# Own-token terms added by GpSimd, layer-0 ratios turned once, layer 1 gated by channel, the head put in a new order

## The edit

Both own-token terms are added into the scan buffers by GpSimd (`add_den`, `add_num`) in place of TensorE's 256 matmuls; the reciprocal and the ratio are formed by channel in SBUF, into `eu`. Layer 0's four ratios are turned to tokens by TensorE (`turn_ratio`) and gated from PSUM; layer 1's ratios stay by channel, its tanh is turned instead (`to_channels`) and gated by channel (`gate1`), straight into `xf`. The maxima of the layer-0 weights are spread over the partitions by a transpose and a matmul in place of GpSimd's reduction. Work changes engines at the start: `own(0)`, `own(1)` and `key_values(1)` go to GpSimd, `arguments(3)` to VectorE. The order of the head is rewritten on every engine; the order from unit 1 on stays.

```diff
+        def ratio_psum(b):
+            return psum[:, (0, 1, 2, 1)[b]].rearrange("p (t c) -> p t c", c=C)
...
             def own(n):
                 l, b = PAIR[n]
                 pool.wait_ge(exp_ready, 3 * b + 2 + l)
-                pool.wait_ge(num_ps, n - 1)
-                nc.gpsimd.tensor_tensor(euv[:, n % 2], eu[l][:, b], kt[:, b], ALU.mult).then_inc(own_pool, 1)
+                if n >= 2:
+                    pool.wait_ge(num_added, n - 1)
+                nc.gpsimd.tensor_tensor(euv[:, n % 2], eu[l][:, b], kt[:, b], ALU.mult).then_inc(own_ready, 1)
+
+            def add_den(n):
+                l, b = PAIR[n]
+                m = sums[:, n % SCANS, :, 1]
+                pool.wait_ge(scans_done, n + 1)
+                pool.wait_ge(exp_ready, 3 * b + 2 + l)
+                nc.gpsimd.tensor_tensor(m, m, eu[l][:, b], ALU.add).then_inc(den_added, 1)
+
+            def add_num(n):
+                m = sums[:, n % SCANS, :, 0]
+                pool.wait_ge(scans_done, n + 1)
+                pool.wait_ge(own_ready, n + 1)
+                nc.gpsimd.tensor_tensor(m, m, euv[:, n % 2], ALU.add).then_inc(num_added, 1)
 
...
+            bias_row_low()
+            add_bias(3)
+            own(0)
+            key_values(1)
+            own(1)
+            key_values(2)
+            key_values(3)
             add_bias(0)
+            add_bias(1)
+            add_den(0)
+            add_num(0)
             add_bias(2)
-            add_bias(3)
-            add_bias(1)
-            bias_row_low()
+            own(2)
+            add_den(1)
+            add_num(1)
+            add_den(2)
+            own(3)
+            add_den(3)
+            add_num(2)
+            add_num(3)
+            row_scales(0)
+            own(4)
             w_low(0, 0)
+            row_scales(1)
             w_low(0, 1)
-            weights_max()
-            own(2)
+            add_num(4)
             w_low(0, 2)
-            row_scales(0)
-            key_values(2)
-            row_scales(1)
-            own(3)
-            arguments(3)
-            own(4)
             hidden_scale(0)
             hidden_scale(1)
+            add_den(4)
+            own(5)
+            add_den(5)
+            hidden_scale(2)
+            own(6)
             w_low(0, 3)
-            hidden_scale(2)
-            key_values(3)
-            own(5)
             hidden_scale(3)
+            add_num(5)
             row_scales(2)
-            own(6)
             own(7)
+            add_den(6)
+            add_num(6)
+            add_num(7)
+            add_den(7)
             row_scales(3)
             hidden_scale(4)
...
-                act.wait_ge(den_ps, n + 1)
-                if n < 2:
-                    act.wait_ge(own_ready, n + 1)
-                else:
-                    act.wait_ge(own_pool, n - 1)
-                nc.scalar.activation(e, psum[:, den_bank(n)], ACT.Relu, bias=denmin[:, 0:1]).then_inc(seed_step, 1)
+                act.wait_ge(den_added, n + 1)
+                act.wait_ge(own_ready, n + 1)
+                nc.scalar.activation(eu[l][:, b], sums[:, n % SCANS, :, 1], ACT.Relu, bias=denmin[:, 0:1]).then_inc(seed_step, 1)
...
-            def x_high(c):
-                act.wait_ge(xt_ps, CK + c + 1)
-                nc.scalar.copy(xt_hi[B][:, c], psum[:, xt_bank(1, c)]).then_inc(x_split, 1)
-
-            def x_copy(c):
-                act.wait_ge(xlo_ready, CK + c + 1)
-                nc.scalar.copy(xf[B][:, c], psum[:, xt_bank(1, c)]).then_inc(x_ready, 2)
+                    nc.scalar.activation(dst[:, c], src, ACT.Identity,
+                                         bias=col(COL_BT, (d - 1) * CK + c),
+                                         scale=col(COL_G, (d - 1) * CK + c)).then_inc(x_ready, 1)
+
+            def x_high(g, c):
+                act.wait_ge(gate1_done, CK * g + c + 1)
+                nc.scalar.copy(xt_hi[g][:, c], xf[g][:, c]).then_inc(x_ready, 2)
 
...
             nc.scalar.preload_act_table_set("natural_log_exp_and_others")
             seed(0)
-            scale(1)
-            w_high(0, 2)
-            scale(2)
-            w_high(0, 3)
+            scale(3)
+            seed(1)
             w0_integers(0)
-            seed(1)
             w0_integers(1)
-            exps(2)
             seed(2)
+            seed(3)
+            scale(4)
             turned_x(0)
+            scale(5)
             gelu0(0)
             turned_x(1)
-            scale(3)
+            w_high(0, 2)
             gelu0(1)
             quantise(0)
-            scale(4)
             gelu0(2)
+            quantise(1)
             turned(0)
-            exps(3)
-            quantise(1)
+            w_high(0, 3)
+            gelu0(3)
             quantise(2)
+            turned(1)
             tanh1(0)
-            gelu0(3)
-            nc.scalar.preload_act_table_set("natural_log_exp_and_others")
-            seed(3)
-            turned(1)
             quantise(3)
             turned(2)
-            scale(5)
+            nc.scalar.preload_act_table_set("natural_log_exp_and_others")
             seed(4)
+            scale(6)
+            seed(5)
+            turned(3)
+            scale(7)
             tanh1(1)
             tanh1(2)
-            scale(6)
-            turned(3)
-            nc.scalar.preload_act_table_set("natural_log_exp_and_others")
-            seed(5)
             tanh1(3)
-            turned_x(2)
             nc.scalar.preload_act_table_set("natural_log_exp_and_others")
             seed(6)
+            turned_x(2)
+            x_high(0, 0)
+            x_high(0, 1)
+            seed(7)
             gelu0(4)
+            gelu(0, 0)
             turned_x(3)
-            scale(7)
+            h_high(0, 0)
+            gelu(0, 1)
+            quantise(4)
+            gelu(0, 2)
...
-                    dve.wait_ge(num_ps, n - SCANS + 1)
+                    dve.wait_ge(ratio_ready, n - SCANS + 1)
...
-            def ratio_parts(n):
+            def reciprocals(n):
                 l, b = PAIR[n]
-                g, ts = b // BPG, slice(b % BPG * BTT, (b % BPG + 1) * BTT)
-                e = eu[l][:, b].rearrange("p c t -> p (c t)")
-                return b, xn[g][:, ts].rearrange("p t c -> p (t c)"), e
-
-            def reciprocals(n):
-                b, dst, e = ratio_parts(n)
+                e, den = eu[l][:, b], sums[:, n % SCANS, :, 1]
                 dve.wait_ge(r0_ready, n + 1)
-                nc.vector.scalar_tensor_tensor(dst, psum[:, den_bank(n)], DEN_MIN, e, ALU.max, ALU.mult).then_inc(den_taken, 1)
+                nc.vector.scalar_tensor_tensor(den, den, DEN_MIN, e, ALU.max, ALU.mult).then_inc(den_taken, 1)
                 dve.wait_ge(den_taken, n + 1)
-                nc.vector.scalar_tensor_tensor(dst, dst, 2.0, e, ALU.subtract, ALU.mult).then_inc(rec_ready, 1)
+                nc.vector.scalar_tensor_tensor(den, den, 2.0, e, ALU.subtract, ALU.mult).then_inc(rec_ready, 1)
 
             def make_ratio(n):
-                b, dst, e = ratio_parts(n)
-                dve.wait_ge(num_ps, n + 1)
+                l, b = PAIR[n]
+                dve.wait_ge(num_added, n + 1)
                 dve.wait_ge(rec_ready, n + 1)
-                nc.vector.scalar_tensor_tensor(dst, psum[:, num_bank(n)], ofac[:, b:b + 1], dst, ALU.mult, ALU.mult).then_inc(ratio_ready, 1)
+                nc.vector.scalar_tensor_tensor(eu[l][:, b], sums[:, n % SCANS, :, 0], ofac[:, b:b + 1], sums[:, n % SCANS, :, 1],
+                                               ALU.mult, ALU.mult).then_inc(ratio_ready, 1)
 
...
-            def gate_and_quantise(b):
+            def gate0(b):
                 g, bb = divmod(b, BPG)
                 dve.wait_ge(tanh0_ready, b + 1)
-                dve.wait_ge(ratio_ready, PAIR.index((0, b)) + 1)
-                dve.wait_ge(wrec_ready, 1)
+                dve.wait_ge(ratio_ps, b + 1)
+                ts = slice(bb * BTT, (bb + 1) * BTT)
+                tg = slice(b * BTT, (b + 1) * BTT)
+                nc.vector.scalar_tensor_tensor(xn[g][:, ts], th[:, tg], 1.0, ratio_psum(b), ALU.add, ALU.mult).then_inc(gated, 1)
+                dve.wait_ge(gated, b + 1)
+                step(nc.vector.tensor_reduce(amx[g][:, ts], xn[g][:, ts], AX_X, ALU.max, apply_absolute_value=True))
+                nc.vector.reciprocal(arx[g][:, ts], amx[g][:, ts]).then_inc(arx_ready, 1)
+
+            def quantise_x(b):
+                g, bb = divmod(b, BPG)
+                dve.wait_ge(arx_ready, b + 1)
                 if g == B:
                     dve.wait_ge(qxt_ps, bb + 1)
                 ts = slice(bb * BTT, (bb + 1) * BTT)
-                tg = slice(b * BTT, (b + 1) * BTT)
-                step(nc.vector.scalar_tensor_tensor(xn[g][:, ts], th[:, tg], 1.0, xn[g][:, ts], ALU.add, ALU.mult))
-                step(nc.vector.tensor_reduce(amx[g][:, ts], xn[g][:, ts], AX_X, ALU.max, apply_absolute_value=True))
-                nc.vector.reciprocal(arx[g][:, ts], amx[g][:, ts]).then_inc(arx_ready, 1)
```

(303 more changed lines are left out.)

38 lines of the change are left out of this document (12 added, 26 removed).

## The computation

```python
def bi_wkv(r, k, v, w, u, time_emb):
    tf = sigmoid(sum(time_emb))
    decay = exp(-exp(w)) * (0.5 + 0.5 * tf)
    ek = exp(minimum(k, 30)); ekv = ek * v
    nf, df = scan(a * decay + ekv), scan(b * decay + ek)      # forward over tokens
    nb, db = the same, backward
    euk = exp(minimum(u + k, 30))
    num = nf + nb - ekv + euk * v
    den = df + db - ek + euk
    return sigmoid(r) * num / maximum(den, 1e-8) * (0.8 + 0.2 * tf)

x = x + ffn0(bi_wkv(x, k, k, w0, u0, cond))  # absmax per row, 256 -> 1024 (gelu) -> 256, 8-bit
z = bi_wkv(x, k, k, w1, u1, cond)
for i in range(6):
    z = gelu(z @ W1[i].T + B1[i]) @ W2[i].T + B2[i] + z   # 256 -> 1024 -> 256
    if i < 5: z = layernorm(z) * g[i] + b[i]
x = x + z
```

## Baseline

| | before |
|---|---|
| median of the runs | 410.14 us |
| the profiled execution, time / span | 409.18 us / 407.4 us |
| TensorE busy (matmul) | 358.6 us, 88% |
| VectorE busy | 284.3 us, 70% |
| ScalarE busy | 270.4 us, 66% |
| GpSimd busy | 45.3 us, 11% |
| mean granted TensorE clock | 0.957 |

### Its profile

One profiled execution on the slowest core, in us unless ns is written; L12 is line 12 of the kernel. 1 busy time (PEld: TensorE's weight loads), 2 busy tenths in 40 slices (PEclk: granted clock), 3 DMA queues, 4 the chain that ended last, 5 costly groups with the idle time before them and its releaser, 6 DMA issues.

```text
span 407.4 us, 5165 instructions
## 1 busy us (share of the span) xinstructions
PE 358.6 (88%) x1800; PEld 288.8 (71%) x1800; DVE 284.3 (70%) x612; ACT 270.4 (66%) x383; POOL 45.3 (11%) x59
## 2 busy tenths in 40 slices
PE   0057789768999997899999999999999999999994
PEld 0057327664678885788888888888888888888883
DVE  4999996999844593675948667594866768584423
ACT  4777479898899676375666848565683846566441
POOL 1642981141100000000000000000000000000000
PEclk9998556899999999999999999999999999999999
DMA  7730101000000002311030111102011110000101
GB/s 232 315 103 0 51 2 51 2 1 1 2 2 0 2 6 97 105 51 51 2 99 5 54 51 53 51 5 100 1 54 51 51 53 0 0 2 1 53 0 52
DMA packets 7488, 18.48 MB, mean 45 GB/s; under 512 B 803, under 2 KB 4131, under 8 KB 7206
## 3 DMA queue, kind: packets, MB, share of 16 engines
q1 hardware_dynamic: 7168, 17.96, 13.1%
q10 hardware_dynamic: 294, 0.19, 0.3%
HBM read 17.10 MB, written 1.05 MB: 45 GB/s over the span
## 4 chain that ended last, share of the span: by engine, by line
PE 68%; DVE 19%; ACT 4%; issue 3%; DMA 3%; POOL 1%; DVEq 0%; SPq 0%; ACTq 0%; POOLq 0%
PE psum L1104 30%; PE psum L1084 29%; DVE sums L661 4%; PE psum L1115 2%; PE psum L1128 2%; PE psum L1037 2%; DVE sums L645 2%; DVE sums L646 2%; PE psum L1038 1%; DMA kt<-k_ch_dram 1%; DMA stage<-w_dram 1%; PE psum L1058 1%; DVE small L695 1%; ACT pre L426 1%; DVE xn L681 1%
## 5 line engine op out<-in xcount | busy, mean ns | idle before, releaser
L456 ACT ACTIVATE gs<-psum,cols 128x512 f32<-128x512 f32 x96 | 66.0, 689 | 90.0 <-PE psum L1084 89.7
L1104 PE MATMUL psum<-h_hi,w2s 128*128 128x512 f32 x384 | 118.8, 391 | 4.1 <-DVE h_lo L779 4.1
L1084 PE MATMUL psum<-xt_hi,w1s 128*128 128x512 f32 x384 | 120.7, 395 | 0.2 <-ACT gs L456 0.2
L779 DVE TENSOR_TENSOR h_lo<-gs,h_hi 128x512 fp32r<-128x512 f32 x96 | 65.9, 688 | 47.1 <-ACT h_hi L464 45.9
L1104 PEld LDWEIGHTS psum<-h_hi,w2s 128*128 128x128 f32 x384 | 71.6, 188 | 19.5 <-DVE h_lo L779 5.0
L1084 PEld LDWEIGHTS psum<-xt_hi,w1s 128*128 128x128 f32 x384 | 70.2, 188 | 13.6 <-ACT gs L456 0.3
L1084 PE MATMUL psum<-xt_lo,w1s 128*128 128x512 f32 x192 | 74.9, 390 | 0.0
L1104 PE MATMUL psum<-h_lo,w2s 128*128 128x512 f32 x192 | 74.8, 389 | 0.0
L464 ACT CAST h_hi<-gs 128x512 fp32r<-128x512 f32 x96 | 59.4, 622 | 2.9
L1084 PEld LDWEIGHTS psum<-xt_lo,w1s 128*128 128x128 f32 x192 | 36.0, 188 | 7.6
L1104 PEld LDWEIGHTS psum<-h_lo,w2s 128*128 128x128 f32 x192 | 36.0, 188 | 7.5
(11 more groups left out here) (123 smaller groups left out, 454.3 us busy)
## 6 DMA issues: line engine op xcount, KB each, us to landing
stage<-w_dram SPq DMA_DIRECT2D x24, 512.0 KB, 3.7
w0raw<-w_dram SPq DMA_DIRECT2D x2, 1024.0 KB, 11.4
kt<-k_ch_dram SPq DMA_DIRECT2D x4, 256.0 KB, 6.0
x_tok<-x_tok_dram SPq DMA_DIRECT2D x1, 1024.0 KB, 8.9
out_dram<-xn SPq DMA_DIRECT2D x8, 128.0 KB, 1.8
condb<-cond_dram ACTq DMA_DIRECT2D x1, 128.0 KB, 5.6
b02b<-b_dram SPq DMA_DIRECT2D x1, 128.0 KB, 8.7
cols<-cols_dram ACTq DMA_DIRECT2D x1, 44.0 KB, 2.8
```

The costliest lines, as they stand in the source:

```text
L456: nc.scalar.activation(gs[:, n % RING], psum[:, n % 2], ACT.Gelu, bias=col(COL_B1, (u // 2) * HK + m)).then_inc(g_ready, 1)
L779: nc.vector.tensor_tensor(h_lo[:, n % RING], gs[:, n % RING], h_hi[:, n % RING].bitcast(F32), ALU.subtract).then_inc(hlo_ready, 1)
L1084: mm = nc.tensor.matmul(psum[:, n % 2], w1s[i % 2][:, c, part, m * P:(m + 1) * P], x[g][:, c], start=(c == 0 and part == 0 and x is xt_hi) ...
L1104: mm = nc.tensor.matmul(psum[:, y_bank(g) + c], w2s[i % 2][:, k, part, c * P:(c + 1) * P], h[:, n % RING], start=(k == 0 and part == 0 and ...
```

## A guess before measuring

VectorE was taken to bound the head, TensorE everything from the first layer-1 matmul; 102.4 + 300.3 + 3.8 - 3 gave a span of 403.5 us, the time some 2.5 us above: 406 us, range 398 to 415.

## On the chip

The kernel now needs 0.98% more time.

| | before | changed |
|---|---|---|
| median | 410.2 us (407.6 to 413.6, 20 runs) | 414.5 us (411.8 to 418.1, 20 runs) |
| ratio to before | | 1.0098 (95% interval 1.0075 to 1.012) |
| profiled execution, time / span | 409.18 / 407.4 us | 412.39 / 410.6 us |
| TensorE busy | 358.6 us | 331.7 us |
| VectorE busy | 284.3 us | 288.6 us |

The head is all that lies ahead of the first layer-1 matmul; a first product of layer 0 takes 256 channels to 1024, a second product takes them back. A pass is one VectorE or GpSimd instruction, and it is called stretched where it takes clearly longer than the same pass does elsewhere.

What follows compares the result with a forecast made beforehand.

Steps and rivals of the forecast that it cites:

- a way to 415 us: In the head, most of 24 passes meet GpSimd, ten collisions instead of three more; layer 1 starts behind 109 us.
- stretched passes: In the head, VectorE passes with both inputs in SBUF meet GpSimd's work; three more collisions than before, +3.4 us.
- start of layer 1: At the first layer-1 matmul, the end of the head: it moves from 107.1 to about 102.4 us.
- the 24 passes meant: VectorE passes with both inputs in SBUF, 24 for 8 before, 0.69 us each, up to 1.81 us beside GpSimd.
- VectorE work that leaves the head, stretching apart: Ahead of layer 1, products, a reciprocal, a ratio, a row maximum and quantising leave, one set of arguments comes: near -4.6 us.
- idle time of VectorE in the head: At 60 to 70 us VectorE was idle for 4.3 us; scans fill most of it, -3.5 us.
- TensorE's work behind the start: Behind the first layer-1 matmul, two more first products of layer 0 at 1.9 us each, +3.8 us.
- TensorE's idle time behind the start: Behind the first layer-1 matmul, some 3 us of idle time go, as ScalarE loads fewer tables and copies less.
- TensorE's 256 matmuls count for little in the head: In the head VectorE sets the pace, so the 256 own-token matmuls on TensorE count for little themselves.

Runs made afterwards that it cites:

- the second profile: The changed kernel as it is, run again on the same chip as the run with added matmuls; 414.4 us, ratio 1.0124 to the kernel before.

## Looking back

### Why the prediction was wrong

The forecast was 406 us, with faster by over 1% as the likeliest outcome (46%). Measured were 414.5 us for 410.2, a ratio of 1.0098: slower, on the border of the two outcomes held less likely (within 1%, 28%, and slower by over 1%, 26%), and inside the stated range of 398 to 415 us by only 0.5 us. The forecast also named a way to 415 us: ten stretched passes in place of three more, and a start of layer 1 behind 109 us. That the time came near it is luck, for the start came at 103.9 us, and of the 24 passes meant only four were stretched.

The main cause of the measured outcome: GpSimd's sixteen additions of 128x512 run beside VectorE, which paces most of the head, and a VectorE pass from SBUF that meets GpSimd's work often takes 1.6 to 1.8 us in place of 0.7 us. With the additions cut to one column the kernel took 408.8 us, ratio 0.9972, so they cost 5.2 us by the ratios, give or take 1.5 us: as much as the whole loss. With the one-column additions followed by full passes of GpSimd on a tile that nobody else uses at that time, it took 413.5 us, ratio 1.0087. Layer 1 started 4.3 us later than with the one-column additions alone (104.3 for 100.0 us), and the only wait for one of those passes, 1.2 us on VectorE, fell where TensorE had work in hand: it is GpSimd's work at that time that costs, not a wait for its results.

That alone does not explain the miss, for even with the additions cut short the ratio was 0.9972 and the forecast comes to 0.990. Here are the steps of the forecast, in us, beside the first profile of the changed kernel:

| step | forecast | measured |
|---|---|---|
| VectorE work that leaves the head, stretching apart | -4.6 | -8.2 |
| idle time of VectorE in the head | -3.5 | -0.5 |
| stretched passes | +3.4 | +5.5 |
| start of layer 1 | 102.4 | 103.9 |
| TensorE's work behind the start | +3.8 | +6.7 |
| TensorE's idle time behind the start | -3 | -0.3 |
| span | 403.5 | 410.6 |

Point by point:

- The step that failed most: that some 3 us of TensorE's idle time behind the start would go, since ScalarE has less to do. No row stood behind it, and the time was not there to be had. In the kernel before, TensorE was idle for 0.3 us from its first layer-1 matmul to 150 us; of the 9.6 us up to the end, the other 9.3 us lie in a wait at 150 to 170 us and in the last 7 us. In the changed kernel it is 9.3 us. From the first layer-1 matmul to the end 301.1 us were forecast; both profiles of the changed kernel have 306.7 us, and the one with the additions cut short has 306.3 us.
- TensorE's work behind the start was put too low as well. The two first products of layer 0 that now stand there took 3.9 us, as forecast. Some 1.9 us more were the clock: behind a wait of 2.9 us at 162 to 165 us nine matmuls of layer 1 took 4.0 us, which take about 2.1 us at the high level, while behind a wait of the same length the kernel before ran at the high one (pairs of 1.15 us for 0.73). In the second profile the first products of layer 1, at 105.7 us, ran slowly in their stead. The rest, about 1 us, is in part the turning of the last batch. With 3.0 us of the two products left out, the kernel took 413.7 us, ratio 1.0103: no gain that can be measured, as TensorE then waited 1.4 us for VectorE at 121 us. What the layer-0 work behind the start costs by itself stays open.
- The step that failed beside it: that scans would fill 3.5 us of the gap in which VectorE waits. The gap was 3.8 us long again, only later, at 76 to 80 us. It is the wait for layer 0's first second product. The layer-0 chain itself starts later (first gelu at 62.9 us for 50.1), and its first products are no faster: their pairs of bf16 matmuls take 1.01 us where 0.60 is the fast level. Four scans done early do not help while VectorE has nothing else it may do in its order.
- A term that was mis-sized: three more collisions than before for +3.4 us. The stretched time grew by 5.5 us, from 5.4 us in five rows of the timeline to 11.0 us in nine. And they were not the passes expected. Only passes with both inputs in SBUF had been counted, and of those four in 24 were stretched, for three in 8 before. The others have one input in SBUF: one that rounds the batch's rows took 2.33 us for 0.29, and one beside the bias row that GpSimd does earlier now took 2.24 us for 0.42.
- Against these stands a term that was too small in its favour: 8.2 us of other work left VectorE ahead of the start and not 4.6. Two row maxima went behind the start and not one, and with them a rounding pass of 0.4 us. This hid part of the other misses in the head.
- That TensorE's 256 matmuls count for little in the head fits the runs. With 128 of them left out of the kernel before, TensorE's busy time fell by 11.3 us and the kernel took 410.2 us, ratio 0.9993. That VectorE sets the pace holds for most of the head, but not at 65 to 80 us, where the chain that ended last runs over TensorE's low-clocked products of layer 0.
- Not foreseen: TensorE, half idle at 90 to 100 us, lets its clock fall (granted 0.67 there). Layer 1 started at 103.9 us in a profile with its first pair of matmuls at 0.73 us, and at 105.7 us in one with it at 1.22 us. With 29 idle-filling matmuls the kernel took 412.5 us for 414.4 beside it, at overlapping intervals. That is suggested, with a profile at either level, not settled in size.

The Trainium skill, "SBUF — State Buffer", section "SBUF: two separate sides", describes a port pair that VectorE and GpSimd share as an exclusive lock, held for a whole instruction, and asked for by VectorE's passes with two SBUF inputs or in a two-port mode. The traces agree for the passes with two SBUF inputs: 0.69 us became 1.64 beside an addition that began 0.5 us earlier, and the additions of the numerators themselves took 1.49 us in the mean where 1.26 is their time alone. That the stretched passes with one input ran in such a mode, no run here shows.

### What to carry to other kernels

Freeing an engine of work that it did in the shade of another gains nothing; ask first which engine sets the pace there (here 11.3 us less of TensorE's busy time changed nothing). Before idle time is counted as a gain, look in the trace where it lies: here 3 us were counted in a part that had 0.3 us. Before elementwise work goes to GpSimd, add up what its passes will do to VectorE's passes on SBUF at that time: here about 1 us for each row that met an addition, 7 of them for sixteen additions, and also to passes that the change does not touch. Taking filler work from TensorE may cost its clock as well, so look at the durations of the first products behind an idle stretch.

### What the runs showed of the hardware

- VectorE's scans with the decay in PSUM and one operand in SBUF were not stretched: means of 661 to 668 ns in the changed kernel, with GpSimd busy beside them.
- The granted clock of a stretch is not to be trusted alone. In the second profile of the changed kernel it reads 1.00 at 104 to 108 us, where the matmul pairs take 1.05 and 1.22 us, the durations of the low level (0.50 in the run with two first products of layer 0 shortened):

```profile
104.00:108.00 4.00, 4.00 (x9) 2.23 (x9) 3.90 (x10) 3.92 (x5) 3.25 (x5) 1.00 0.00 0
```

The same holds at 60 to 80 us of the changed kernel. The Trainium skill, "TensorE: Matmul & The Clock Gate", section "Seeing it yourself", warns that trace events of the clock have been seen to be unreliable; this trace agrees, and the durations decide.
- With the additions cut to one column, a GpSimd addition of 128x2 took 0.19 to 0.23 us in ten of sixteen cases, for 1.26 us of a full one, and 0.56 to 0.71 us in four others, each beside a VectorE pass with both inputs in SBUF. So GpSimd's passes are stretched by VectorE's too.
